# The first layer's weight split moved from GpSimd to ScalarE and VectorE, and the first Gram copies to ScalarE alone

**Profiler page.** How to read it: one execution, slowest core, us unless ns; L and a number is a source line. 1 busy time by engine, 2 the same in 40 slices (tenths; PEclk the granted TensorE clock), 3 DMA queues, 4 the chain that set the end, 5 groups by cost and what they waited for, 6 DMA issues and landing times.

```text
span 363.7 us, 10170 instructions
## 1 busy us (share of the span) xinstructions
PE 342.7 (94%) x4156; PEld 323.5 (89%) x4156; DVE 250.2 (69%) x188; ACT 194.8 (54%) x347; POOL 253.6 (70%) x272
## 2 busy tenths in 40 slices
PE   1987759999999999999999999999999999999997
PEld 0877649999999998999999998999999998999985
DVE  4779778978379673978379773979379673972320
ACT  2398856474445654475445654475445654464423
POOL 6777876877777777777777777777777777775020
DMA  7997323343232523433233523442332523221000
GB/s 225 387 369 217 99 58 91 78 121 85 75 104 86 151 60 100 100 108 94 76 99 85 151 60 101 100 115 87 80 93 87 151 57 103 72 65 45 21 22 0
DMA packets 23179, 38.89 MB, mean 107 GB/s; under 512 B 7156, under 2 KB 12156, under 8 KB 23164
## 3 DMA queue, kind: packets, MB, share of 16 engines
q1 hardware_dynamic: 14627, 21.67, 19.2%
q0 software_dynamic: 8320, 16.83, 17.3%
q10 hardware_dynamic: 217, 0.20, 0.4%
HBM read 35.52 MB, written 0.01 MB: 98 GB/s over the span
## 4 chain that ended last, share of the span: by engine, by line
PE 80%; DVE 6%; ACT 5%; DMA 5%; issue 3%; POOL 0%; SPq 0%; DVEq 0%; ACTq 0%; POOLq 0%
PE psT L334 18%; PE psT L335 17%; PE psT L371 8%; PE psG L371 8%; PE psM L400 8%; DMA ids<-lookup_ids 4%; PE psM L388 4%; PE psM L393 4%; PE psM L389 4%; PE psT L350 4%; PE psG L350 3%; DVE onehot L519 2%; PE psM L408 2%; DVE table_low L545 2%; ACT table_high L621 1%
## 5 line engine op out<-in xcount | busy, mean ns | idle before, releaser
L302 POOL DMA_INDIRECT rows<-tbl,idx x256 | 244.2, 954 | 79.1 <-issue 76.0
L519 DVE TENSOR_TENSOR onehot<-psI,row_number 128x2048 fp32r<-128x2048 f32 x79 | 176.3, 2282 | 31.5 <-ACT psI L613 20.4
L334 PE MATMUL psT<-onehot,table_high 128*128 128x256 f32 x608 | 149.8, 287 | 2.6 <-DVE onehot L519 2.3
L335 PE MATMUL psT<-onehot,table_low 128*128 128x256 f32 x608 | 146.9, 283 | 0.0
L334 PEld LDWEIGHTS psT<-onehot,table_high 128*128 128x128 f32 x608 | 116.2, 191 | 6.7 <-issue 3.5
L335 PEld LDWEIGHTS psT<-onehot,table_low 128*128 128x128 f32 x608 | 116.4, 191 | 0.0
L639 ACT ACTIVATE vecT<-psT 128x256 f32<-128x256 f32 x80 | 51.5, 644 | 60.0 <-PE psT L335 59.9
L497 DVE COPY gsb<-psT 27x432 f32<-27x432 f32 x32 | 19.4, 606 | 30.4 <-PE psT L371 26.0
L371 PEld LDWEIGHTS psT<-vecT 128*64 128x64 f32 x1024 | 31.2, 138 | 6.7 <-issue 4.8
L371 PE MATMUL psT<-vecT 128*64 128x54 f32 x1024 | 33.2, 223 | 3.1 <-ACT vecT L639 1.7
L371 PE MATMUL psG<-vecT 128*64 128x54 f32 x1024 | 33.1, 222 | 0.1
(11 more groups left out here) (68 smaller groups left out, 326.0 us busy)
## 6 DMA issues: line engine op xcount, KB each, us to landing
ids<-lookup_ids SPq DMA_DIRECT2D x39, 256.0 KB, 3.9
raw_table<-tbl SPq DMA_DIRECT2D x10, 512.0 KB, 10.5
rows<-tbl,idx POOLq DMA_INDIRECT x256
raw_w<-w_terms SPq DMA_DIRECT2D x5, 256.0 KB, 7.8
terms<-dense_t SPq DMA_DIRECT2D x8, 128.0 KB, 2.5
terms<-gsb SPq DMA_DIRECT2D x16, 39.0 KB
terms<-gsb SPq DMA_DIRECT2D x16, 36.0 KB
w2s<-w SPq DMA_DIRECT2D x1, 512.0 KB
```

Source lines behind the costliest of these rows:

```text
L302: pool.indirect_dma_start(out=rows[b][:, s, :], out_offset=None, in_=table, in_offset=bass.IndirectOffsetOnAxis(ap=idx[:, 2 * turn + b, s: ...
L334: pe.matmul(o, table_high[u][:, k, :], hot, start=k == 0, stop=False)
L335: last = pe.matmul(o, table_low[u][:, k, :], hot, start=False, stop=k == BLOCKS - 1)
L519: dve.tensor_tensor(onehot[u % HOTS][:, :, :], (psM[:, 0, 0:SPAN] if first and u == 0 else psI[n][:, u % 2, :]) .unsqueeze(1).to_broadcast ...
```

**Timings so far.**

| what | value |
|---|---|
| time, median of 3 | 366.17 us |
| the profiled execution's own time / its span | 365.55 us / 363.7 us |
| TensorE matmul, busy | 342.7 us, 94% of the span |
| VectorE, busy | 250.2 us, 69% |
| ScalarE, busy | 194.8 us, 54% |
| GpSimd, busy | 253.6 us, 70% |
| chain that ended last | TensorE 80%, VectorE 6%, ScalarE 5%, DMA 5%, issue 3%, GpSimd 0% |

**Task.**

```
combined = concat([dense[:, None, :], tbl_0[ids[:, 0]], ..., tbl_25[ids[:, 25]]], axis=1)  # 2048 x 27 x 128
inter = einsum('bfd,bgd->bfg', combined, combined)[:, iu0, iu1]      # the 351 pairs of 27 vectors
h = concat([dense, inter, dense], axis=1)                            # 2048 x 607
h = maximum(h @ W_top1 + b_top1, 0)                                  # 607 x 512
h = maximum(h @ W_top2 + b_top2, 0)                                  # 512 x 256
y = h @ W_top3                                                       # 256 x 1
```

**Modification.** The sum of the two dense weight blocks goes from GpSimd to VectorE, in the first turn, behind `low_table(0)`. The low parts of the four weight blocks are no longer made by GpSimd; ScalarE copies each raw block into a PSUM bank (`weights_to_bank`: two before the second turn's lookups, two behind its seventh), and VectorE subtracts (`low_weights`: two blocks behind the one-hot matrix of lookup 5, two behind that of lookup 8). The first turn's first Gram matrices are copied by ScalarE alone, four copies per bank pair where it made two; VectorE gives its semaphore in advance. ScalarE's and VectorE's second turn is unrolled ahead of their loops.

```
@@ gpsimd
-            def split_weights():
-                for n in range(LOOKUPS, ITEMS):
-                    raw, high, low = item(n)
-                    pool.wait_ge(item_high, SPLIT_AT[n] + 1)
-                    pool.wait_ge(item_low, SPLIT_AT[n])
-                    pool.tensor_tensor(low, raw, high.bitcast(fp32), ALU.subtract).then_inc(item_low, 1)
-                    pool.wait_ge(item_in[ITEMS - 1], 2 * 16)
-                    pool.tensor_tensor(raw_w[:, COLS, :], raw_w[:, COLS, :], raw_w[:, TERMS, :], ALU.add)\
-                        .then_inc(w_dense_ready, 1)
-                        if (turn, b, s) == (1, 0, 3 * PACK):
-                            split_weights()
@@ vector
+            def add_w_dense():
+                dve.wait_ge(item_in[ITEMS - 1], 2 * 16)
+                dve.tensor_tensor(raw_w[:, COLS, :], raw_w[:, COLS, :], raw_w[:, TERMS, :], ALU.add)\
+                   .then_inc(w_dense_ready, 1)
+            def low_weights(j):
+                n = LOOKUPS + j
+                _, high, low = item(n)
+                dve.wait_ge(item_high, SPLIT_AT[n] + 1)
+                dve.wait_ge(raw_in_bank, SPLIT_AT[n] + 1)
+                dve.tensor_tensor(low, psM[:, j % 2, :], high.bitcast(fp32), ALU.subtract).then_inc(item_low, 1)
             low_table(0)
+            add_w_dense()
             make_onehot(1, 0)
             low_table(1)
+            dve.sem_inc(vector_gram, 2)
             low_table(2)
-            gram(0, 0, True)
             low_table(3)
-            def one_turn(turn, more):
+            def one_turn(turn, more, first=False):
                 for u in range(HOTS, LOOKUPS - 1):
                     make_onehot(turn, u)
+                    if first and u % HOTS == HOTS - 1:
+                        for j in ((0, 1) if u == 2 * HOTS - 1 else (2, 3)):
+                            low_weights(j)
-            with dve.Fori(1, TURNS - 1) as turn:
+            one_turn(1, True, True)
+            with dve.Fori(2, TURNS - 1) as turn:
@@ scalar
+            def weights_to_bank(j):
+                act.wait_ge(item_low, LOOKUPS + max(0, j - 1))
+                act.activation(psM[:, j % 2, :], raw_w[:, j, :], ACT.Copy).then_inc(raw_in_bank, 1)
             def gram(turn, b, first=False):
...
-                    for q in (0, 1):
+                    for q in (0, 1, 2, 3) if first and b == 0 else (0, 1):
             for n in range(LOOKUPS, ITEMS):
                 high_item(n)
-            def one_turn(turn, more):
+            weights_to_bank(0)
+            weights_to_bank(1)
+            def one_turn(turn, more, first=False):
                 for u in range(MID):
                     move_lookup(turn, u)
...
+                if first:
+                    weights_to_bank(2)
+                    weights_to_bank(3)
                 high_terms(turn - 1, 0)
-            with act.Fori(1, TURNS - 1) as turn:
+            one_turn(1, True, True)
+            with act.Fori(2, TURNS - 1) as turn:
```

**Effect.** The edit cost 1.2% of the run time.

The changed kernel takes 370.97 us (median of 4 runs, 370.26 to 372.4), the kernel before 366.84 us (4 runs). The ratio is 1.0122, with a 95% interval of 1.0088 to 1.0155: slower by 4.1 us, as forecast, and 1.0 us above the predicted 370.0 us. Of that 1.0 us, 0.7 us is the kernel before, which the prediction took at its first median of 366.17 us.

What follows compares the result with a forecast made beforehand. TensorE was taken to bound the kernel from the third turn on, so time could change only before about 80 us. Losses of 1.2 + 2.56, about 3.8 us, gave 370.0 us, range 368.0 to 371.8.

Steps and rivals of the forecast that it cites:

- GpSimd's relief buys nothing: From the third turn on: TensorE is always busy and waits for no gather, so removing 5.63 us of GpSimd subtractions gains nothing.
- VectorE's four subtractions in a stream without gaps: Second turn, 60.40 to about 79.3 us: four weight subtractions of 0.64 us each enter VectorE's gapless work, adding 2.56 us.
- The rival: Earlier transposes carry through turn 0, TensorE's idleness before lookup 9 absorbs most VectorE work: near 366.5 us; within 0.5%: 0.12.
- The parts forecast to be harmless: ScalarE's two extra bank copies delay lookup 2, but VectorE stays later; the dense sum fits an idle gap of VectorE.
- The Gram copies delay the end of turn 0 by 1.2 us: End of turn 0: doubled ScalarE copies delay table 3's raw copy about 2.1 us, VectorE's subtraction from 50.99 to 52.2.
- The transposes started sooner: End of turn 0: TensorE's next transposes may start about 0.5 us sooner, because VectorE's copy at 48.48 is gone.

**Why the prediction was right, and what it lacked.**

The main cause of the measured outcome, 4.1 us slower, is that work was taken from an engine that nobody waited for, GpSimd, and given to the two engines that TensorE waits for in the first 85 us. The prediction added two losses to the time before: 1.2 us for Gram copies that now keep ScalarE from work at the end of the first turn (turn 0), and 2.56 us for four weight subtractions that VectorE does in the second turn; 3.8 us, and so 370.0 us. The two losses do add up. With the Gram copies shared by ScalarE and VectorE again, and only the weight split moved, the kernel took 368.67 us, 1.0061 of the time before; with only the Gram copies moved to ScalarE it took 368.88 us, 1.0065; with both, 1.0122.

**GpSimd's relief buys nothing: right.** The prediction argued that TensorE is busy for all of a 41 us turn and never waits for a gather. With GpSimd still doing four subtractions amid its gathers, which kept it from gathering for 6.1 and then 4.6 us, the changed kernel's ratio to the time before was 1.0134 (1.0081 to 1.0187), against 1.0122: no difference that can be told.

**VectorE's four subtractions in a stream without gaps, 2.56 us: right.** They cost 2.40 us in the trace, since VectorE's stream from the third one-hot matrix of the second turn to its last grew from 18.87 to 21.27 us with no pause in it, and TensorE's last wait of that turn, ahead of the last of its ten lookups, ends with it. The rival, that idle time of TensorE ahead of that lookup would absorb most of this, had no ground: before the change the lookup started at 79.33 us with no wait ahead of it that the trace lists, just as VectorE was done (79.27 us). The parts forecast to be harmless were harmless. When ScalarE's first copies of raw weights into PSUM banks were moved out of TensorE's way (with the Gram copies shared again), TensorE's wait ahead of the third lookup fell from 1.74 to 0.32 us, the next wait for VectorE grew from 0.64 to 1.22 us instead, and the time stayed at 1.0069 of before (1.0036 to 1.0102). The sum of the dense weight blocks on VectorE, 0.68 us, is followed by a wait of 1.65 us, and the next one-hot matrix starts at 42.61 us, as it did before (42.63). That the second turn was unrolled was undone in no run; from the last lookup of that turn to the end the profiles take 284.2 us after and 284.4 us before, so it cost nothing there.

**The Gram copies delay the end of turn 0 by 1.2 us: right for the wait.** The transposes started sooner as forecast, at 49.24 and not 49.85 us, but ScalarE's raw copy of table 3 came 2.12 us later, and what hangs on it, VectorE's subtraction, 1.31 us later (52.30 for 50.99). The Gram matrices lost 1.32 us to waits.

**What the sum lacked: TensorE's clock.** The prediction counted TensorE's new wait only by the work that ended later. In the changed kernel TensorE waited 1.49 us, worked for about 1 us, and waited 2.79 us more; the granted clock was 0.50, that is 1.2 GHz of 2.4, from near 54 us until past 60 us, and 64 small matmuls that take 2.08 us took 3.67. The prediction put nothing in its sum for this. Against a profile of the kernel before at full clock this is 1.73 us (0.45 in four transposes, 1.28 in the Gram matrices). When TensorE did eight transposes four times over in that wait, the clock stayed at full in the profile, the 3.67 us were 2.08 again, and the kernel took 369.23 us and not 370.97, though it did more work and the transposes behind that wait began at the same 53.09 us. The Trainium skill says on the page "TensorE: Matmul & The Clock Gate", Part 1, that the clock gate passes half of the pulses by default and that activity releases the throttle; this trace agrees, with 0.50 and 1.00 as the levels and idleness ahead of the fall.

**Why the forecast was nonetheless near.** The prediction started from a median of the kernel before, and that kernel loses clock too, only not always: of 36 executions 11 had a mean clock of 1.000 (mean time 365.55 us), and 21 had 0.991 or less (366.90 us at 0.991). The changed kernel had 0.991 or 0.986 in all of its four. Compared at one clock, the change costs 3.8 us (370.73 for 366.90 at 0.991; 4.1 us at 0.986, with one execution of the changed kernel), and with the repeated transposes, which spare it the fall, 3.7 us (369.26 for 365.55 at 1.000): the 3.8 us of the sum. The terms hold in the same way: with the Gram copies shared again the loss at equal clock is 2.0 to 2.8 us, where 2.56 were forecast, and with the Gram copies alone on ScalarE it is 0.9 us at 0.986 and 1.5 us at 0.991, where 1.2 were. What goes beyond that is that a loss of clock which was frequent has become the rule. By means over all executions, 371.15 less 366.53 us, the change costs 4.6 us, so that this share is some 0.8 to 0.9 us; four executions of the changed kernel do not fix it better. So the number came near in part by luck: the time that the prediction started from already held most of the loss that its sum left out.

The same page of the Trainium skill warns in Part 1 that the clock's ramp differs from run to run of one kernel, since the hardware's watch runs free of the program. The 0.986 to 1.000 of the kernel before, in executions of the same program, fit that; but no trace here shows the fall in the kernel before, so where it happens there was not seen.

**One thing stays open.** In four of the five profiles at full clock the second Gram matrices of turn 0 take longer, by some 0.5 to 0.9 us, than in the fifth, that with the repeated transposes: from their start to VectorE's copy of their second half it is 4.58 us before the change, 4.45 to 4.88 us in the other three, and 3.98 us with the repeated transposes. TensorE waits there for nothing that the profile shows, and the granted clock was full in all five. This was not explained.

**What to carry to other kernels.**

Ask of each engine whether anyone waits for it before relieving it: an engine that is 70% busy and never waited for gives nothing back, while an engine that is less than 70% busy on average can be without a gap in the one stretch that counts, and there each added microsecond is lost in full. A longer wait of TensorE can also cost what it does to the clock, as here, so a sum of waits can come out too low where TensorE is left nearly idle. Where the granted clock differs between executions of one kernel, compare executions of equal clock before putting a small difference down to a cause.

**What the runs showed of the hardware.**

A wait of TensorE that was filled with useless transposes made the kernel 1.7 us faster: 369.23 us for 370.97 us. The same program, on one core, is granted a different mean clock from one execution to the next: the kernel before had 0.986 to 1.000, and took 365.55 us at 1.000 and 368.31 us at 0.986, means that lie 2.8 us apart with nothing changed in the program.
